# An early half-block load and a 512-column product in a graph and expert kernel

**Profiler page.** One profiled execution on the slowest core, in us unless ns is written; L12 is line 12 of the kernel. 1 busy time (PEld: TensorE's weight loads), 2 busy tenths in 40 slices (PEclk: granted clock), 3 DMA queues, 4 the chain that ended last, 5 costly groups with the idle time before them and its releaser, 6 DMA issues. The chain is left out here.

```text
span 1082.1 us, 21968 instructions
## 1 busy us (share of the span) xinstructions
PE 959.8 (89%) x8293; PEld 757.4 (70%) x8293; DVE 632.6 (58%) x1681; ACT 410.0 (38%) x742; POOL 250.9 (23%) x296
## 2 busy tenths in 40 slices
PE   4788999999997999999999999999993299999960
PEld 1667988898896888878888845555672177777750
DVE  7776787787780465550000004766677577777756
ACT  5575788777672010110000011222333033333325
POOL 2200000000000011110000002254555546566630
PEclk9799999999998999999999999989895599999995
DMA  8643556555437687774444725365523322222229
GB/s 271 203 179 142 206 205 234 211 204 212 175 146 264 215 282 240 235 290 145 150 153 153 246 79 205 101 234 191 169 70 138 98 62 85 82 85 81 85 74 331
DMA packets 96049, 187.45 MB, mean 173 GB/s; under 512 B 7102, under 2 KB 71102, under 8 KB 95686
## 3 DMA queue, kind: packets, MB, share of 16 engines
q1 hardware_dynamic: 74006, 125.37, 32.7%
q0 software_dynamic: 18272, 56.14, 15.4%
q10 hardware_dynamic: 3664, 4.47, 1.3%
HBM read 109.07 MB, written 76.88 MB: 172 GB/s over the span
## 5 line engine op out<-in xcount | busy, mean ns | idle before, releaser
L998 PE MATMUL ps<-region 128*128 128x257 f16 x1250 | 165.2, 273 | 0.0
L1024 PE MATMUL ps<-ef,blocks 125*128 125x257 f16 x1250 | 140.7, 274 | 7.4 <-DMA blocks<-counts_dst_side 7.4
L1043 PE MATMUL ps<-blocks,ef 125*128 125x512 f16 (+2 forms) x700 | 142.5, 365 | 1.1 <-DVE ef L1435 1.1
L961 PE MATMUL ps<-region 128*128 128x256 f16 x1250 | 140.1, 274 | 2.0 <-issue 2.0
L1024 PEld LDWEIGHTS ps<-ef,blocks 125*128 125x128 f16 x1250 | 122.5, 98 | 25.6 <-issue 7.6
L961 PEld LDWEIGHTS ps<-region 128*128 128x128 f16 x1250 | 122.7, 98 | 19.3 <-issue 2.2
L998 PEld LDWEIGHTS ps<-region 128*128 128x128 f16 x1250 | 115.1, 98 | 12.1
L695 ACT ACTIVATE region<-ps 128x500 f16<-128x500 f32 (+1 forms) x175 | 95.6, 546 | 62.8 <-PE ps L932 61.0
L1043 PEld LDWEIGHTS ps<-blocks,ef 125*128 125x128 f16 x700 | 69.6, 101 | 68.8 <-issue 4.3
L1262 DVE TENSOR_TENSOR blocks<-edge_cols,iota_h 128x1024 f16<-128x1024 f16 (+1 forms) x175 | 109.4, 625 | 0.0
L932 PE MATMUL ps<-blocks 128*128 128x125 f16 x1250 | 101.4, 220 | 8.5 <-DVE blocks L1262 6.2
(11 more groups left out here) (254 smaller groups left out, 1247.0 us busy)
## 6 DMA issues: line engine op xcount, KB each, us to landing
ounts_src_side_then_rows<-region SPq DMA_DIRECT2D x25, 800.0 KB, 4.5
counts_dst_side<-region SPq DMA_DIRECT2D x25, 800.0 KB, 3.3
region<-ounts_src_side_then_rows SPq DMA_DIRECT2D x25, 800.0 KB, 4.3
blocks<-counts_dst_side SPq DMA_DIRECT2D x10, 1664.0 KB, 9.4
stage<-L_ffn_W POOLq DMA_DIRECT2D x32, 512.0 KB, 5.4
blocks<-counts_dst_side SPq DMA_DIRECT2D x10, 1536.0 KB, 6.4
weights_split<-region POOLq DMA_DIRECT2D x16, 512.0 KB, 6.3
region<-weights_split POOLq DMA_DIRECT2D x16, 512.0 KB, 5.8
```

The source lines that it names most:

```text
L961: ins = e.matmul(ps[:, bank, 0:D], counts[:, a, :], feat[:, a, part * LOW:part * LOW + D], start=a == 0 and part == 0, stop=a == NT - 1 an ...
L998: ins = e.matmul(ps[:, 4 + s % 2, 0:n], counts[:, a, :], feat[:, a, at:at + n], start=a == 0 and at == 0, stop=a == NT - 1 and at == LOW, ...
L1024: ins = e.matmul(ps[:, node_bank(b0 + k), 0:n], blocks[0:SROWS, h % 3, s - s0, k * P:(k + 1) * P], ef[0:SROWS, s, at:at + n], start=s == 0 ...
L1043: ins = e.matmul(ps[:, 2 * (n % 2) + fb, 0:w], ef[0:SROWS, s, part * LOW + fb * P:part * LOW + (fb + 1) * P], blocks[0:SROWS, h % 3, s - s ...
```

**Starting point.**

| what | value |
|---|---|
| time before, median of 3 runs | 1081.94 us (1081.45 to 1083.9) |
| profiled execution: its time, its span | 1083.9 us, 1082.1 us |
| granted TensorE clock, mean | 0.941 |
| PE, PEld, DVE, ACT, POOL busy | 959.8, 757.4, 632.6, 410.0, 250.9 us |
| L1024 matmuls, 1250, first and last start | 340.5 to 480.8 us |
| L961 matmuls, 1250, first and last start | 483.2 to 623.0 us |
| L1043 matmuls, 700, first and last start | 624.4 to 810.9 us |

**Computes.**

```python
# x: 3125 x 256; 103125 edges (src, dst), sorted by dst, self loops among them
def _hypergraph_conv(x, hei, W, b, num_nodes, num_edges):
    src, he = hei[0], hei[1]
    xw = x @ W.T
    deg_n = segment_sum(ones, src); deg_e = segment_sum(ones, he)
    d_inv = where(deg_n > 0, 1.0 / deg_n, 0.0)
    b_inv = where(deg_e > 0, 1.0 / deg_e, 0.0)
    edge_feat = b_inv[:, None] * segment_sum(xw[src], he, num_segments=num_edges)
    out = d_inv[:, None] * segment_sum(edge_feat[he], src, num_segments=num_nodes)
    return out + b

def gnn(x, W1, b1, W2, b2, prelu_a, edges):
    out = prelu(_hypergraph_conv(x, edges, W1, b1), prelu_a)
    out = _hypergraph_conv(out, edges, W2, b2)
    return prelu(out + x, prelu_a)

x = x + gnn(layernorm(x), ...)
x = x + top2_of_8_experts(layernorm(x), ...)   # 256 -> 512 -> 256, exact gelu
```

**Modification.** The ring of `blocks` starts at its third slot instead of the first. The first half block (strips 0 to 12 of the first four node tiles) is loaded into that slot after strip 16 has been stored in the counting, once the stores of strips 0 to 12 and of the edge words have landed; `sync_blocks` leaves it out. In the second layer, the high part and the rest of a node's features lie side by side, one matmul of 512 columns takes both, and VectorE adds the two halves of the bank in `vector_both_rest`. The code for uncovered graphs loads the half block again at its end.

```diff
--- before.py
+++ after.py
@@ -194,6 +194,9 @@
         code_f = flat[:, 3 * W5:4 * W5]
         in_window = flat[:, 4 * W5:5 * W5]
         blk_f = blocks[:, :, :, :].rearrange("p a b c -> p (a b c)").bitcast(F32)
+        def block_slot(h):
+            return blocks[:, (h + 2) % 3, :, :]
+
         OH_RING = 4
         OHW = 4 * P * 2 // 2
         ohA, ohQ = [blk_f[:, k * OH_RING * OHW:(k + 1) * OH_RING * OHW].bitcast(F16).rearrange(
@@ -330,6 +333,7 @@
         X_HALVES = [(0, 12), (12, NT)]
         CODES_AT = {1: 1, 3: 2, 5: 3, NQ + 1: 4}
         QUAD_BANKS = (0, 1, 7)
+        FIRST_HALF_AT = 16
 
 
         COUNT_SCALE = 0.25
@@ -345,6 +349,8 @@
                              ("degree", 1), ("bound", 1), ("inverse", 1), ("high", 1), ("rest", 1)]:
                 g_at[s, name] = clock
                 clock += by
+        g_at["again"] = clock
+        clock += 16
         G_END = clock
 
         def general_begins(e):
@@ -372,6 +378,8 @@
                 e.dma_start(srcside_dram[s], strips[:, 0, :]).then_inc(s_general, 16)
                 e.wait_ge(s_general, g_at[s, "store_turned"])
                 e.dma_start(dstside_dram[s, 0:SROWS, :], g_dst_side).then_inc(s_general, 16)
+            e.wait_ge(s_general, g_at["again"])
+            first_half_block(e, s_general)
             e.wait_ge(s_general, G_END)
 
         def general_scalar(e):
@@ -511,6 +519,11 @@
                 e.dma_start(srcside_dram[s], strips[:, s % 2, :]).then_inc(s_src_stored[s % 2], 16)
                 e.wait_ge(s_turned_out, len(TGROUPS) * (s + 1))
                 e.dma_start(dstside_dram[s], strips[:, 2 + s % 2, :]).then_inc(s_dst_stored[s % 2], 16)
+                if s == FIRST_HALF_AT:
+                    for b in range(2):
+                        e.wait_ge(s_dst_stored[b], 16 * ((HALVES[0][1] + 1 - b) // 2))
+                    e.wait_ge(s_words_stored, 32)
+                    first_half_block(e, s_block[0])
             unless_covered(e, general_sync)
             e.wait_ge(s_onehot_used, NS * NQ)
             sync_blocks(e, 0)
@@ -552,16 +565,24 @@
             a0, a1 = OUTS[k]
             return a0 + (a1 - a0 + 1) // 2
 
+        def first_half_block(e, loaded):
+
+            s0, s1 = HALVES[0]
+            e.dma_start(block_slot(0)[:, 0:s1 - s0, 0:BLOCKS[0][1] * P],
+                        dstside_dram.rearrange("s p n -> p s n")[:, s0:s1, 0:BLOCKS[0][1] * P]).then_inc(loaded, 16)
+
         def sync_blocks(e, layer):
             for bi, (b0, bn) in enumerate(BLOCKS):
                 for hi, (s0, s1) in enumerate(HALVES):
                     h = (layer * NB + bi) * 2 + hi
+                    if h == 0:
+                        continue
                     if layer == 0:
                         for b in range(2):
                             e.wait_ge(s_dst_stored[b], 16 * ((s1 + 1 - b) // 2))
                     if h >= 3:
                         e.wait_ge(s_p2, h - 2)
-                    e.dma_start(blocks[:, h % 3, 0:s1 - s0, 0:bn * P],
+                    e.dma_start(block_slot(h)[:, 0:s1 - s0, 0:bn * P],
                                 dstside_dram.rearrange("s p n -> p s n")[:, s0:s1, b0 * P:(b0 + bn) * P]).then_inc(s_block[h % 3], 16)
 
 
@@ -957,9 +978,7 @@
                 for a in range(NT):
                     if s == 0:
                         e.wait_ge(s_feat2, a + 1)
-                    for part in range(2):
-                        ins = e.matmul(ps[:, bank, 0:D], counts[:, a, :], feat[:, a, part * LOW:part * LOW + D],
-                                       start=a == 0 and part == 0, stop=a == NT - 1 and part == 1)
+                    ins = e.matmul(ps[:, bank, 0:2 * D], counts[:, a, :], feat[:, a, 0:2 * D], start=a == 0, stop=a == NT - 1)
                 ins.then_inc(s_p1, 1)
             tensor_second_product(e)
             tensor_experts(e)
@@ -1021,7 +1040,7 @@
                     for k in range(bn):
                         for s in range(s0, s1):
                             for at, n in ((0, D + 1), (LOW, D)):
-                                ins = e.matmul(ps[:, node_bank(b0 + k), 0:n], blocks[0:SROWS, h % 3, s - s0, k * P:(k + 1) * P], ef[0:SROWS, s, at:at + n],
+                                ins = e.matmul(ps[:, node_bank(b0 + k), 0:n], block_slot(h)[0:SROWS, s - s0, k * P:(k + 1) * P], ef[0:SROWS, s, at:at + n],
                                                start=s == 0 and at == 0, stop=s == NS - 1 and at == LOW, skip_group_check=True)
                         if k < bn - 1 and hi == 1:
                             ins.then_inc(s_nodes, 1)
@@ -1041,7 +1060,7 @@
                         for fb in range(FB):
                             for part in range(2):
                                 ins = e.matmul(ps[:, 2 * (n % 2) + fb, 0:w], ef[0:SROWS, s, part * LOW + fb * P:part * LOW + (fb + 1) * P],
-                                               blocks[0:SROWS, h % 3, s - s0, 0:w], start=s == 0 and part == 0, stop=s == NS - 1 and part == 1)
+                                               block_slot(h)[0:SROWS, s - s0, 0:w], start=s == 0 and part == 0, stop=s == NS - 1 and part == 1)
                                 if fb == FB - 1 and part == 1 and s == s1 - 1:
                                     ins.then_inc(s_p2, 1)
                         if s == 2 and bi >= 2:
@@ -1288,7 +1307,7 @@
                     e.scalar_tensor_tensor(out=split[:, i % 2, 2 * H:4 * H], in0=stage[:, i % 2, :], scalar=(sW2 if i % 2 else sW1)[:, 0:1],
                                            in1=split[:, i % 2, 0:2 * H], op0=ALU.mult, op1=ALU.subtract).then_inc(s_split, 1)
             for s in range(NS):
-                vector_rest(e, s, NS + s, 6 + s % 2)
+                vector_both_rest(e, s, v, settle)
             for bi in range(NB):
                 if bi >= 2:
                     vector_logits(e, bi - 2, v)
@@ -1435,6 +1454,18 @@
             e.scalar_tensor_tensor(out=ef[0:SROWS, s, LOW:LOW + D], in0=ps[0:SROWS, bank, 0:D], scalar=binv[0:SROWS, s:s + 1], in1=ef[0:SROWS, s, 0:D],
                                    op0=ALU.mult, op1=ALU.subtract).then_inc(s_rest, 1)
 
+        def vector_both_rest(e, s, v, settle):
+
+            sums, inv = ps[0:SROWS, 6 + s % 2, :], binv[0:SROWS, s:s + 1]
+            e.wait_ge(s_high, NS + s + 1)
+            if s >= 2:
+                e.wait_ge(s_rest, NS + s - 1)
+            e.scalar_tensor_tensor(out=work[0:SROWS, s % 2, :], in0=sums[:, 0:D], scalar=inv, in1=ef[0:SROWS, s, 0:D],
+                                   op0=ALU.mult, op1=ALU.subtract).then_inc(vstep, v.one())
+            settle()
+            e.scalar_tensor_tensor(out=ef[0:SROWS, s, LOW:LOW + D], in0=sums[:, D:2 * D], scalar=inv, in1=work[0:SROWS, s % 2, :],
+                                   op0=ALU.mult, op1=ALU.add).then_inc(s_rest, 1)
+
         def vector_first_layer(e, a, v, settle):
             bi, last = [(i, a == t[1] - 1) for i, t in enumerate(TILES) if t[0] <= a < t[1]][0]
             sums = ps[:, node_bank(a), :]
@@ -1455,7 +1486,7 @@
             settle()
             e.tensor_copy(feat[:, a, 0:D], work[:, 1, :]).then_inc(vstep, v.one())
             settle()
-            e.tensor_tensor(feat[:, a, LOW:LOW + D], work[:, 1, :], feat[:, a, 0:D], ALU.subtract).then_inc(s_feat2, 1)
+            e.tensor_tensor(feat[:, a, D:2 * D], work[:, 1, :], feat[:, a, 0:D], ALU.subtract).then_inc(s_feat2, 1)
 
         def vector_norm_sums(e):
             e.wait_ge(s_stage_used, 2 * NE)
```

**After the run.** Run time stayed within half a per cent, down by 0.47%.

Over five runs each on the same chip the changed kernel took 1077.8 us (1075.47 to 1078.94) and the kernel before 1082.94 us (1081.45 to 1083.9). The ratio is 0.9953, with a 95% interval of 0.9937 to 0.9969: 5.1 us less, and between 3.4 and 6.8 us by the interval. The profiled execution took 1078.94 us, with a span of 1077.1 us against 1082.1 us before.

What follows compares the result with a forecast made beforehand. TensorE was taken to set the pace at both places: 1081.9 us less 2.5 (early load), less 5.3 (wide product), plus 0.5 (second VectorE step) gave 1074.6, less 0.2 of clock 1074.4 us; range 1070.8 to 1078.5.

Steps and rivals of the forecast that it cites:

- The wide product: Second layer's first product: 25 strips of 25 matmuls of 512 columns take 133.1 us instead of 138.5, 5.3 us less.
- The early half block: Start of first layer's second product: the wait for the block goes, TensorE still held until about 338 to 339; 2.5 us.
- What the clock would give back: After the start of the first layer's second product: a shorter idle may give back some clock, 0.2 us.
- The second VectorE step: Second layer's first product: hidden by two banks in the steady state, exposed after the last strip, costing 0.5 us.
- That the gain reaches the end: After the two products: TensorE paces what follows, so the gain should reach the end; no separate size.
- stall the counting: Slower case: longer rest and 1.7 MB load among the stores stall the counting, wide matmuls gain nothing; 1084.5 us, slower 0.02.

**Why the time fell by 5.1 us and not by the 7.5 us forecast.**

The main cause of the measured 5.1 us (1082.94 to 1077.8) is two savings on TensorE's path; they are separate and, timed alone, of about equal size. TensorE no longer waits for the first half block, which shortens the idle time ahead of the first layer's second product from 7.37 to 3.67 us. The second layer's first product pays what a matmul costs beside its columns (about 4 ns) 625 times instead of 1250, which shortens each of its 25 strips from 5.53 to 5.42 us, 2.7 us in all, less 0.5 us for the second VectorE step. Each part alone was timed: the early half block took the kernel to 0.9980 (0.9966 to 0.9994) of its time, the wide product to 0.9976 (0.9966 to 0.9986), and both together to 0.9953. The forecast of 1074.4 us meant 7.5 us of gain; the time lay inside its range, and the direction was right, but two of the terms were mis-sized, in opposite directions. Of the 3.4 us between 1074.4 and 1077.8, 1.0 us is the kernel before, whose median was 1081.94 us in three runs and 1082.94 in five.

**The wide product, forecast 5.3 us, measured 2.7: the step that failed.** The forecast took 213 ns for a matmul of 512 columns by dividing a window of 23 us by the 108 matmuls counted in it. A window counts every matmul that overlaps it, those already under way at its edge too, and one is recorded with 379 ns while the next starts some 216 ns after it. The same line, read as an uninterrupted run in the timeline of the kernel before, is 117 matmuls in 25.42 us:

```profile
624.82 25.42 PE L1043 MATMUL ps<-blocks,ef 125*128 125x512 f16 x117
```

With the last one's own 0.38 us taken off, that is 25.04 / 116 = 215.9 ns from start to start. So the count made the period 1.3% too short, where less than 4% was to be had. The same reading gives 110.7 ns for 256 columns (544 in 60.37 us), and for the changed product (261 in 56.78 us) 56.40 / 260 = 216.9 ns:

```profile
559.83 60.37 PE L961 MATMUL ps<-region 128*128 128x256 f16 x544
```

```profile
559.74 56.78 PE L981 MATMUL ps<-region 128*128 128x512 f16 x261
```

At the granted 2.4 GHz, 256 columns are 106.7 ns and 512 are 213.3 ns. So a matmul of this product costs its columns and 4.0 ns (256) or 3.6 ns (512) beside them, and doubling the width about halves what is paid beside the columns and does not remove it: 2 x 110.7 - 216.9 = 4.5 ns a pair, 625 pairs, 2.8 us. The 216.9 ns was also not to be had from the other line: its 215.9 ns, taken over, would still have been 1.0 ns a matmul, 0.6 us in all, too short. The amount beside the columns differs from product to product. The first layer's second product, with 125 rows and 257 and 256 columns in turn (256.5 on average, 106.9 ns), runs at (90.39 - 0.27) / 809 = 111.4 ns, 4.5 ns above its columns, where the other product with 125 rows, at 512 columns, has 2.6:

```profile
379.80 90.39 PE L1024 MATMUL ps<-ef,blocks 125*128 125x256 f16 x810
```

Why it differs stays open. The Trainium skill, "TensorE: Matmul & The Clock Gate", section "Wait — 56ns, not 53.3ns?", states a fixed cost of about 2.5 ns per matmul at the full clock and 215.7 ns for 512 columns. The trace agrees for the line with 125 rows and 512 columns (215.9 ns) and shows about a nanosecond more for the product with 128 rows that was changed (216.9 ns). The forecast also set 138.5 less 133.1 us down as 5.3, which is 5.4.

**The early half block, forecast 2.5 us, measured 3.7 us of idle time (2.2 us of the kernel's time, 0.6 to 3.7).** The mechanism was right in its main step: with the half block in place the reason "DMA" goes, and the branch around the skipped code stands behind it. With that branch taken out of TensorE's program alone, the idle time fell from 3.67 to 1.96 us and ended with VectorE's column of ones, so 1.7 us belong to the branch. Its size was mis-read. The forecast took over from ScalarE's 5.8 us that TensorE, too, would be held until 338 to 339 us, and that two block loads would be filling the DMA rings meanwhile. From 340.54 us that leaves 1.5 to 2.5 us, of which it took the upper end. In the changed kernel the two loads were issued only 1.3 us after TensorE's last matmul of the counting, and with the loads held back until the branch was passed, TensorE's idle time was 3.70 us, the same. The Trainium skill, "Runtime: NRT & Kernel Launch", section "Instruction fetch mechanics", says that a taken branch to a far target stops the engine until its instructions are fetched. The traces agree with a stall of that kind: in the five kernels with TensorE's branch, a packet of the instruction queue that goes with TensorE's program (q8) was moved 0.5 to 1.25 us behind the last matmul of the counting, and in the kernel without the branch none was moved in the first 8 us. How the 1.7 us divide between reading the flag and such a fetch, no run here separates.

**What the clock would give back, forecast 0.2 us, measured nothing.** The shorter idle time still drops TensorE to its lower clock, and so does the 1.96 us of the kernel without the branch (clock 0.50 from 333 to 335 us). The product behind it was busy for 140.7 us before and 140.8 us after. How long the lower clock lasts did not follow the idle time in the six profiled executions: the product was busy for 140.7 to 141.0 us in four of them (idle 7.37, 3.67, 3.70 and 1.96 us) and for 142.2 and 142.3 us in two (idle 7.21 us with the wide product alone, 3.72 us with the early half block alone).

**The second VectorE step, forecast 0.5 us, measured 0.52** (idle time 1.09 to 1.61 us), and hidden in the other strips, which end as evenly as before.

**That the gain reaches the end** held for the whole graph part: the expert stage starts 6.1 us earlier. The early load did not stall the counting, which ended at 332.65 us against 333.17 us before. In the profiled execution the expert stage then ran 1.1 us longer, with a clock of 0.76 instead of 0.90 in its first 20 us. This is one execution. By the starts of the stages in the two profiled executions, 0.5 us of lead came in the counting, 3.7 us with the idle time and 2.0 us from there to the start of the second layer's second product; the last stage gave back 1.1 us, and the spans are 5.0 us apart. Why the early half block alone was worth 2.2 us by the ratio, with its 3.7 us at the edge of the interval, stays open.

**What to carry to other kernels.**

Where a stream of matmuls already runs at nearly a column per cycle, estimate a wider moving operand as what a matmul of that same stream costs beside its columns (here 4 ns) times the matmuls it removes, and take the period from an uninterrupted run in the timeline (duration less the last one's own, by the count less one), not from the count in a window. Before an early load is credited with a whole wait, look for what each engine does behind the same point: here a branch around code that never ran stood right behind the wait, and taking it out of TensorE's program shortened the same idle time by another 1.7 us.

**What was not expected of the hardware.**

ScalarE's stop behind its branch depends on when the block loads are issued. It was 5.83 us in the kernel before and 5.90 us with the wide product alone; in both the loads went out more than a microsecond before ScalarE's last work ahead of the branch ended. It was 3.20 us with both changes and 3.35 us with the early block alone, where the loads went out 0.3 us after it, and 2.96 us with the loads held back. The packets of a second instruction queue, q14, move in step with it. In all six traces one of them was moved 1.5 to 2.3 us before ScalarE started again: at 338.2 to 338.4 us in the kernel before (start at 339.96), but at 334.65 to 334.9 us in the changed kernel (start at 336.82). Counted from TensorE's last matmul of the counting, that packet came at about 5.0 us in the two kernels with the stop of 5.8 to 5.9 us and at 2.0 to 2.5 us in the other four. That the loads' traffic delays ScalarE's instructions fits these numbers, but that the packet is ScalarE's is inferred from its time only. TensorE in the same two kernels cannot show such a delay in its idle time, since it waited for the half block (7.37 and 7.21 us); the packet of its own instruction queue, q8, came at about 1.0 and 0.75 us there, against 0.5 to 0.75 us in the three others that have it.

The counting, which the change barely touches, ended between 330.3 and 333.2 us in six profiled executions. Windows of the kernel before and then of the one with the early block alone show the granted clock of the first stretches:

```profile
20.00:40.00 20.00, 15.19 (x72) 0.74 0.60 211
40.00:60.00 20.00, 13.98 (x93) 0.83 0.88 309
```

```profile
20.00:40.00 20.00, 14.56 (x73) 0.83 0.59 208
40.00:60.00 20.00, 13.18 (x94) 0.91 0.88 309
```

The first finished the counting at 333.17 us, the second at 330.95 us. Together with a drop of the clock that did or did not fall into the second layer's first product (140.1 and 138.5 us for the same 1250 matmuls), this is of the size of the effects studied here, so a stage's own busy time tells more than a single span.
